# Mixture of experts after a graph layer: expert results added straight into the output by accumulating indirect transfers

**Trace summary.** The page is one execution under the profiler, slowest core; times in us unless marked ns, Lnnn a source line. Parts: engine busy times, 40 slices in busy tenths (PEclk is TensorE's granted clock), DMA queues, the critical chain, the costliest instruction groups (busy, mean ns, idle before and its releaser), DMA issues.

```text
span 2138.3 us, 38973 instructions
## 1 busy us (share of the span) xinstructions
PE 1796.0 (84%) x10770; PEld 1518.8 (71%) x10770; DVE 1046.4 (49%) x2315; ACT 839.9 (39%) x2352; POOL 1059.0 (50%) x1033
## 2 busy tenths in 40 slices
PE   5768899899887878777777857999999999999970
PEld 3555676677555666666666747999999999999970
DVE  5678887998578767544445893111111111111117
ACT  4511571177311555222223444444444444444430
POOL 2127777788777777777777601222222222222210
PEclk9989999999989899899998779999999999999995
DMA  5113333323333333333333432131231313313129
GB/s 170 66 61 100 92 93 100 100 84 87 99 100 102 91 90 90 99 104 98 100 100 100 142 105 72 37 120 59 95 120 37 118 36 120 120 35 119 37 67 319
DMA packets 97777, 207.70 MB, mean 97 GB/s; under 512 B 21090, under 2 KB 61450, under 8 KB 93572
## 3 DMA queue, kind: packets, MB, share of 16 engines
q0 software_dynamic: 47808, 130.61, 20.8%
q1 hardware_dynamic: 36360, 62.95, 8.9%
q10 hardware_dynamic: 13500, 12.83, 1.7%
HBM read 374.08 MB, written 33.14 MB: 190 GB/s over the span
## 4 chain that ended last, share of the span: by engine, by line
PE 49%; POOL 25%; issue 10%; DVE 10%; DMA 4%; ACT 1%; SPq 1%; DVEq 0%; ACTq 0%; POOLq 0%
POOL arena L487 25%; PE bank L1001 18%; PE bank L1013 17%; PE bank L949 7%; DMA arena<-ytab,arena 2%; PE bank L815 2%; DMA agg<-ztab 1%; PE bank L761 1%; PE bank L991 1%; DVE agg L1504 1%; SPq L337 1%; DMA gw<-in_gw2t 1%; PE bank L893 1%; DVE arena L1104 1%; DVE node L1620 1%
## 5 line engine op out<-in xcount | busy, mean ns | idle before, releaser
L487 POOL DMA_INDIRECT arena<-ytab,arena x784 | 834.7, 1065 | 259.0 <-issue 231.0
L949 PE MATMUL bank<-arena 128*128 x2368 | 656.4, 414 | 155.1 <-SPq L384 77.7
L949 PEld LDWEIGHTS bank<-arena 128*128 128x128 f32 x2368 | 453.6, 204 | 260.2 <-issue 201.6
L680 ACT ACTIVATE arena<-bank,agg 128x128 f32<-128x128 f32 x848 | 311.0, 368 | 376.0 <-PE bank L1001 318.4
L1001 PEld LDWEIGHTS bank<-arena,agg 128*128 128x128 f32 x3392 | 398.0, 193 | 6.4 <-DVE arena L1586 1.0
L1001 PE MATMUL bank<-arena,agg 128*128 128x128 f32 x3392 | 398.5, 276 | 0.6 <-DVE arena L1586 0.6
L1504 DVE TENSOR_TENSOR agg<-agg,bank 128x257 f32 x592 | 248.5, 420 | 278.4 <-PE bank L949 252.8
L1013 PE MATMUL bank<-agg,arena 128*128 128x256 f32 x1696 | 383.6, 379 | 0.0
L574 ACT ACTIVATE arena<-arena 128x1024 f32<-128x1024 f16 x148 | 156.4, 1057 | 532.3 <-DVE arena L1306 522.8
L1013 PEld LDWEIGHTS bank<-agg,arena 128*128 128x128 f32 x1696 | 314.0, 190 | 38.3
L500 POOL DMA_INDIRECT xn<-xtab,arena x106 | 102.9, 971 | 347.9 <-ACT arena L674 223.1
(11 more groups left out here) (219 smaller groups left out, 1305.9 us busy)
## 6 DMA issues: line engine op xcount, KB each, us to landing
agg<-in_w SPq DMA_DIRECT2D x212, 1024.0 KB
agg<-in_b SPq DMA_DIRECT2D x106, 128.0 KB
arena<-ytab,arena POOLq DMA_INDIRECT x784, 2.8
agg<-ztab SPq DMA_DIRECT2D x24, 512.0 KB, 11.4
xtab<-xn ACTq DMA_DIRECT2D x49, 128.0 KB, 2.0
ytab<-arena SPq DMA_DIRECT2D x12, 512.0 KB, 2.9
out<-node ACTq DMA_DIRECT2D x12, 512.0 KB
node<-in_x SPq DMA_DIRECT2D x6, 896.0 KB, 12.5
```

The costliest lines, as they stand in the source:

```text
L487: pool.indirect_dma_start(out=rows[:, v % RU, h, 0:D], out_offset=None, in_=ytab[:, :], in_offset=bass.IndirectOffsetOnAxis(ap=rowidx[g % ...
L680: act.activation(hT[:, m, :], bank[1 + m % 4][:, 0:T], ACT.Relu, bias=b1b[:, b, m:m + 1]).then_inc(s_fr, 1)
L949: mm = pe.matmul(bank[n % NPS][:, 0:W], onehot[n // QUAD % 2][:, n % QUAD, h, :], pair[:, h * W:(h + 1) * W], start=(h == 0), stop=(h == H ...
```

**Old kernel.**

| what | value |
|---|---|
| time, median of 3 runs | 2141.15 us (2139.07 to 2143.77) |
| profiled execution's own time | 2140.09 us |
| its span | 2138.3 us |
| granted TensorE clock, mean of the span | 0.934 |
| busy: PE, DVE, ACT, POOL | 84%, 49%, 39%, 50% |
| expert matmuls L1001 and L1013, busy | 398.5 us and 383.6 us |
| idle of L1001 and of L1013 before them | 0.6 us and 0.0 us |
| chain that ended last, by engine | PE 49%, POOL 25%, issue 10%, DVE 10%, DMA 4% |
| PE busy from 1600 to 2050 us | 450 of 450 us |
| PE busy from 2090 us to the end | 0 |

**Computes.**

```python
def gnn(x, W1, b1, W2, b2, dst, src):          # x is layernormed
    agg = segment_sum(x[src], dst); cnt = segment_sum(ones, dst)
    return x @ W1.T + b1 + (agg / maximum(cnt, 1)[:, None]) @ W2.T + b2

def ffn(x, Wg, bg, W1, b1, W2, b2):            # x is layernormed
    scores = x @ Wg.T + bg
    top, idx = top_k(scores, 2); p = softmax(top)
    combine = sum(p[..., None] * one_hot(idx, 8), axis=-2)
    out = 0
    for e in range(8):
        h = relu(x @ W1[e].T + b1[e])
        out = out + combine[:, e:e+1] * (h @ W2[e].T + b2[e])
    return out

h   = x + gnn(layernorm(x), ...)
out = h + ffn(layernorm(h), ...)
```

**Patch.**

`out` is first filled with h, block by block, by stores issued beside the last segments. The softmax weights are turned on TensorE and stored to a small table `ptab`; for each tile a third indirect transfer gathers the 128 weights. VectorE multiplies the tile's result by them after adding the bias, and the scatter adds it to `out` in memory. Since both rows of one node may lie in neighbouring tiles, a scatter waits until the one before has landed. Empty slots get an index out of bounds. The stage that read `ztab` back is gone.

Around this, the choice of experts works in four chunks of rows (21, 14, 7, 7) and not in seven blocks, ScalarE norms the last 14 rows and SyncE stores them, the self term lags by one step more, and the placements of the first group are issued within the linear stage to the end.

```diff
+CHUNK = [0, 21, 35, 42, 49]
+LATE = 35
+NOWHERE = 1 << 20
-    ztab = nc.dram_tensor("ztab", [K * NP + SLOTS, D], F32, kind="Internal").ap()
+    ptab = nc.dram_tensor("ptab", [K * NP, 1], F32, kind="Internal").ap()
...
 # SyncE
+            for t in range(LATE, NT):
+                sp.wait_ge(s_xn3, t - LATE + 1)
+                sp.dma_start(xt_v[t], xn[:, t % U, :]).then_inc(s_xst[t % U], 16)
...
+            sp.wait_ge(s_prow, 1)
+            sp.dma_start(ptab.rearrange("(c p) a -> c (p a)", p=P), prob_rows[0:COLS_E, :]).then_inc(s_ptab, 16)
...
             for b in range(2):
                 sp.wait_ge(s_sc2[b], 16 * TT * TILES // 2)
-            sp.wait_ge(s_fo, TILES)
-            for i in range(ZS):
-                b = i % ZB
-                if i >= ZB:
-                    sp.wait_ge(s_mix, (i - ZB + 1) * ZU)
-                for k in range(K):
-                    a = k * NP + i * ZU * P
-                    if i < ZS - 1:
-                        sp.dma_start(z[:, b, k], ztab[a:a + ZU * P, :].rearrange("(u p) d -> p u d", p=P)).then_inc(s_z[b], 16)
...
 # GpSimd
+            def fetch_weights(j, b):
+                pool.wait_ge(s_pst, j + 1)
+                pool.sem_inc(s_pass)
+                for n in range(TT):
+                    pool.indirect_dma_start(out=weight[:, b, n:n + 1], out_offset=None, in_=ptab[:, :],
+                                            in_offset=bass.IndirectOffsetOnAxis(ap=pstage[:, b, n:n + 1], axis=0)).then_inc(s_pg[b], 16)
 
-            def deliver(j, b):
+            def deliver(j, b, landed):
                 pool.wait_ge(s_sst, j + 1)
                 pool.wait_ge(s_fo, j + 1)
+                if landed is not None:
+                    pool.wait_ge(s_sc2[1 - b], 16 * TT * landed)
                 pool.sem_inc(s_pass)
                 for n in range(TT):
-                    pool.indirect_dma_start(out=ztab[:, :], out_offset=bass.IndirectOffsetOnAxis(ap=sstage[:, b, n:n + 1], axis=0),
-                                            in_=ysb[:, b, n, :], in_offset=None).then_inc(s_sc2[b], 16)
+                    pool.indirect_dma_start(out=out[:, :], out_offset=bass.IndirectOffsetOnAxis(ap=sstage[:, b, n:n + 1], axis=0),
+                                            in_=ysb[:, b, n, :], in_offset=None, bounds_check=N - 1, oob_is_err=False,
+                                            compute_op=ALU.add).then_inc(s_sc2[b], 16)
...
+            pool.wait_ge(s_out, 16 * (NB + 1))
...
+            with pool.Fori(1, TILES // 2 - 1) as i:
                 for b in range(2):
                     fetch(i * 2 + b + 2, b, True)
-                    deliver(i * 2 + b, b)
+                    deliver(i * 2 + b, b, i + b)
+                    fetch_weights(i * 2 + b + 2, b)
...
 # ScalarE
+            def kept(i):
+                a = i * U * P
+                full = U if i < NB - 1 else U - 1
+                act.wait_ge(s_h, (i + 1) * U)
+                act.dma_start(out[a:a + full * P, :].rearrange("(u p) d -> p u d", p=P), node[:, i * U:i * U + full, :]).then_inc(s_out, 16)
...
+            def normed_late(t):
+                i, u = t // U, t % U
+                act.wait_ge(s_rs2, i - LATE // U + 1)
+                act.wait_ge(s_xst[u], 16 * i)
+                act.activation(xn[:, u, :], row_of(t), ACT.Identity, bias=less_mean_scaled[:, t - LATE:t - LATE + 1], scale=rstd[:, t:t + 1]).then_inc(s_xn3, 1)
...
 # VectorE, in tail(r)
-                for at, do in enumerate((spread_out, scores, best_0, chosen_0, best_1, chosen_1, counted_tokens)):
+                for at, do in enumerate((spread_out, scores)):
...
+                for c in range(NCH):
+                    choices(c, r - 9 - CHUNK[c + 1])
-                if 0 <= r - 16 < NT:
+                if 0 <= r - 16 < LATE:
                     normed(r - 16)
...
 # VectorE, in copy_out(j, b, half, first)
                 v.tensor_tensor(ysb[:, b], bank[5 + b][:, 0:TT * D].rearrange("p (n d) -> p n d", d=D),
-                                b2b[:, b:b + 1, :].to_broadcast([P, TT, D]), ALU.add).then_inc(s_fo, 1)
+                                b2b[:, b:b + 1, :].to_broadcast([P, TT, D]), ALU.add).then_inc(s_fb, 1)
+                v.wait_ge(s_fb, j + 1)
+                v.wait_ge(s_pg[b], (half + 1) * 16 * TT)
+                v.tensor_scalar(ysb[:, b, 0], ysb[:, b, 0], weight[:, b, 0:1], None, ALU.mult).then_inc(s_fo, 1)
...
-            for i in range(ZS):
-                b = i % ZB
-                v.wait_ge(s_z[b], 16 * K * (i // ZB + 1))
-                for u in range(min(ZU, NT - i * ZU)):
-                    t = i * ZU + u
-                    lanes = P if t < NT - 1 else TAIL
-                    h = node[0:lanes, t, :]
-                    step(v.scalar_tensor_tensor(out=h, in0=z[0:lanes, b, 0, u], scalar=prob[0:lanes, 0, t:t + 1], in1=h, op0=ALU.mult, op1=ALU.add))
-                    v.scalar_tensor_tensor(out=h, in0=z[0:lanes, b, 1, u], scalar=prob[0:lanes, 1, t:t + 1], in1=h,
-                                           op0=ALU.mult, op1=ALU.add).then_inc(s_mix, 1)
```

More of the change, by code:

```diff
@@ L246, in gnn_moe @@
         prodx_ge = take(max(NT * E, TILES * E // 2))
[L247 to L250, removed]
+        score, prodx = (a.rearrange("p (t e) -> p t e", e=E) for a in (take(NT * E), prodx_ge[:, 0:NT * E]))
+        sel = [take(NT * E).rearrange("p (t e) -> p t e", e=E) for _ in range(2)]
+        both_of, incl_of = take(NT * E), take(NT * E)
+        fresh_of = take16(NT * E)
         top = take(K * NT).rearrange("p (k t) -> p k t", k=K)
         ex, chosen = take(NT), take(NT)
-        tot = take(NB * E).rearrange("p (i e) -> p i e", e=E)
-        below = take((NB + 1) * E).rearrange("p (i e) -> p i e", e=E)
+        tot = take(NCH * E).rearrange("p (i e) -> p i e", e=E)
+        below = take((NCH + 1) * E).rearrange("p (i e) -> p i e", e=E)
+        less_mean_scaled = take(NT - LATE)
         tokpos = take(K * NT).rearrange("p (k t) -> p k t", k=K)
@@ L262, in gnn_moe @@
         tiles_f, tiles_to, slot_of = take(E), take(E), take(E)
-        base = take(NB * E).rearrange("p (i e) -> p i e", e=E)
+        base = take(NCH * E).rearrange("p (i e) -> p i e", e=E)
         ge = prodx_ge.bitcast(F16)[:, 0:TILES * E].rearrange("p (j e) -> p j e", e=E)
@@ L269, in gnn_moe @@
         prob = take(K * NT).rearrange("p (k t) -> p k t", k=K)
-        gidx, sidx = take(SC, I32), take(SC, I32)
+        pidx, oidx = take(SC, I32), take(SC, I32)
+        gidx = take(SC, I32)
         texp = take(TILES, I32)
-        gstage, sstage = (take(2 * TT, I32).rearrange("p (b n) -> p b n", b=2) for _ in range(2))
+        gstage, sstage, pstage = (take(2 * TT, I32).rearrange("p (b n) -> p b n", b=2) for _ in range(3))
+        weight = take(2 * TT).rearrange("p (b n) -> p b n", b=2)
+        prob_rows = take(P)
         assert room[0] <= free_to, (room[0], free_to)
@@ L320, in gnn_moe @@
             "ffn_transposed", "ffn_xT", "ffn_hidden", "ffn_relu", "ffn_out", "ffn_biased"))
-        s_z, s_mix, s_out = [sem(f"z_in{b}") for b in range(ZB)], sem("mixed"), sem("out_stored")
+        s_prob, s_pT, s_prow, s_ptab = (sem(n) for n in ("weights_ready", "weights_turned", "weight_rows", "weights_stored"))
+        s_pst, s_pg, s_fb = sem("weights_staged"), [sem(f"weights_in{b}") for b in (0, 1)], sem("ffn_unweighted")
+        s_out = sem("h_stored")
         x_v = x[0:(NT - 1) * P, :].rearrange("(t p) d -> p t d", p=P)
@@ L501, in fetch @@
                                             in_offset=bass.IndirectOffsetOnAxis(ap=gstage[:, b, n:n + 1], axis=0)).then_inc(s_g2[b], 16)
-            def deliver(j, b):
+            def fetch_weights(j, b):
[5 more added lines that the diff above has]
+            def deliver(j, b, landed):
                 pool.wait_ge(s_sst, j + 1)
                 pool.wait_ge(s_fo, j + 1)
+                if landed is not None:
+                    pool.wait_ge(s_sc2[1 - b], 16 * TT * landed)
                 pool.sem_inc(s_pass)
                 for n in range(TT):
-                    pool.indirect_dma_start(out=ztab[:, :], out_offset=bass.IndirectOffsetOnAxis(ap=sstage[:, b, n:n + 1], axis=0),
-                                            in_=ysb[:, b, n, :], in_offset=None).then_inc(s_sc2[b], 16)
+                    pool.indirect_dma_start(out=out[:, :], out_offset=bass.IndirectOffsetOnAxis(ap=sstage[:, b, n:n + 1], axis=0),
+                                            in_=ysb[:, b, n, :], in_offset=None, bounds_check=N - 1, oob_is_err=False,
+                                            compute_op=ALU.add).then_inc(s_sc2[b], 16)
             fetch(0, 0, False)
             fetch(1, 1, False)
-            with pool.Fori(0, TILES // 2 - 1) as i:
+            pool.wait_ge(s_ptab, 16)
+            fetch_weights(0, 0)
+            fetch_weights(1, 1)
+            pool.wait_ge(s_out, 16 * (NB + 1))
+            for j in range(2):
+                fetch(j + 2, j, True)
+                deliver(j, j, j if j else None)
```

(108 more changed lines are left out.)

51 lines of the change are left out of this document (23 added, 28 removed).

**Outcome.** Run time went down by 2.6%.

The changed kernel takes 2085.77 us (median of 4 runs, 2079.06 to 2089.25) against 2141.28 us for the kernel before (median of 4). The ratio is 0.974, with a 95% interval of 0.971 to 0.977: 55.5 us, or 2.6%, less.

The account below looks back on a forecast made before the run. TensorE, busy without a gap in the expert stage, was taken as the bound. From 2141 us, 58 less at the end and 3 less ahead of the stage gave 2080 us, range 2069 to 2093.

Parts of the forecast that it names:

- The end: After the last tile: 61 us of combination stage go, a multiplication and slower accumulating scatter come, 58 us less.
- The stage should keep its length.: Expert stage: the new work hides under TensorE, at 7.24 us per tile, so no time is added.
- the 5.5 us that were allowed: Expert stage: an accumulating scatter landing within about 5.5 us is in time for the relu and costs nothing.
- The transfers of GpSimd: Expert stage: GpSimd issues three transfers of about 1 us each in 7.24 us, which fits.
- Ahead of the stage: Before the expert stage: 4 to 5 us less in routing, 1 to 3 us back for storing h, net about 3.
- The routing: Routing tail: about 11 norms of 0.35 to 0.41 us leave VectorE's chain, fewer steps choose experts, 4 to 5 us less.
- The strongest way to the other side: Expert stage: scatters landing in 8 us or more make tiles about 9 us, total about 2270 us; chance of slower 0.06.

**Why the total was right and some of its steps were not.**

**The main cause of the measured 55.5 us is the combination stage that is gone.** From the last bias step to the end it took 65.0 us before and 10.7 us after, 54.3 us less. The kernel before with this stage left out and h stored beside the last segments took 2089.3 us, 51.0 us less than with it, and its end came 10.8 us after the last bias step. With the accumulating scatter the end was no longer than with the plain one of that kernel, 10.7 against 10.8 us.

**The end.** The forecast was 58 us less: 0.6 us for the multiplication and 2 to 3 us more for an accumulating landing, and the span over when the last scatter has landed. It was 54.3 us. The landing was sized too large: the last scatter landed in 2.7 us, the median one in 3.9, where a plain one took 2.4. What was put at nothing is a closing behind it: the last scatter, issued at 2068.3, had landed at 2071.0, and the span ended at 2077.3, 6.2 us later. In the kernel before the last store was issued at 2133.6 and the span ended at 2138.3, so landing and closing together took 4.8 us there. Why the closing is longer behind an indirect transfer of GpSimd is open; with the plain scatter of the kernel without its stage it was 7.2 us.

**"The stage should keep its length."** This step failed. The expert stage became 16.4 us longer (776.9 against 760.5 us). In quiet tiles the reasoning held: a landing of 3.9 us is below the 5.5 us that were allowed, and TensorE kept 7.245 us per tile on average. But the median row was used for all tiles, and at the seven expert switches over 2 MB of weights for each of two buffers fill the DMA engines (busy share 0.89 against 0.27 in a quiet stretch). There a scatter took up to 9.2 us to land, ScalarE waited up to 7.1 us for it ahead of its relus, and TensorE waited 5.2 us in all for relus. A second path was not in the reasoning at all: the gather of the rows of the coming tile stands behind the scatter and the gather of the weights in GpSimd's order, and TensorE waited 7.9 us in all for its rows. The transfers of GpSimd were also put at about 1 us each, where the accumulating scatter kept it busy for 1.62 us. With all tiles on one expert's weights, the stage took 760.5 us and the kernel 2067.0 us, 22.2 us less than a control of 2089.2 us, which is the changed kernel timed again with two waits written differently.

A warning could be read in the trace of the kernel before, though not in the maximum of 12.3 us that the view of `ztab` gives: that is a read of 512 KB in the combination stage. For the scatters alone the view is

```profile
DMA to landing us min/median/max: 2.4/2.4/6.4
```

and its landings above 5.5 us, the bound of the forecast, all belong to tiles beside the seven switches. They cost the kernel before nothing, but left little room for a slower scatter.

**What makes the switches dearer.** Not the accumulation alone, and not the third transfer alone. Against 19.9 us lost in the control, 10.0 us were lost with a plain scatter, where TensorE's waits for gathered rows fell from 7.0 to 1.6 us, and 9.4 us without the gather of the weights. In the kernel before without its combination stage, which has neither of the two, nor the wait for the scatter before, nor the multiplication, 0.4 us were lost. Each loss is from one execution, and the same code lost 16.2 us in one and 19.9 in another, so the halves are rough, and how the rest divides between the two additions, the wait and the multiplication is not shown. At one switch the scatter that followed a late one was issued 1.7 us after the end of its multiplication, where 1.1 us is usual, so the wait held it back by some 0.6 us there. What that wait costs in all wasn't tried, since two scatters may add to the same row: the Trainium skill, page "DMA: Bandwidth & Descriptors", section "Rules for kernel authors", says that an accumulate reads its destination and writes it later, so that an addition landing in between is lost. No run here shows such a loss.

**Ahead of the stage.** Forecast were 3 us net: 4 to 5 us from fewer steps of VectorE in the routing tail, less 1 to 3 us for the stores of h. It was 23.1 us (11.5 + 3.4 + 8.2). The term that was missing is the start of the gathers, which came 11.5 us earlier (133.9 against 145.4). GpSimd issues the 784 gathers one behind the other for some 1,070 us, and waits only some 10 us of that for others, so such a start is carried on. The placements of the first group within the linear stage explain 8.0 us of it: with them put back, the first gather came at 144.6 and not at 136.6, and the total rose from 2089.2 to 2096.3 us, with intervals that overlap. The gathers themselves were 3.4 us shorter; kernels with the same gather code ranged from 1069.0 to 1074.5 us, so this is no effect of the change that is shown.

**The routing.** From the last gather to the first tile it was 8.2 us less, in a place that was not forecast. The forecast was that some 11 norms less would shorten the chain of VectorE that ends the routing tail. Those norms did go, but the tail behind the last segment didn't shrink: up to the first one-hot matrix of the tokens (the 0/1 matrices that place the tokens in their slots) it took 22.6 us before and 23.7 us after, since VectorE now stood idle in it, 2.21 us for the square roots of ScalarE and 1.38 us for TensorE:

```profile
1233.03 0.20 DVE L1415 RECIPROCAL rstd<-std 128x7 f32<-128x7 f32 x1 [2.21 <-ACT std L631]
...
1242.13 0.17 DVE L1583 TENSOR_SCALAR arena<-bank 128x8 int32<-128x8 f32 x1 [1.38 <-PE bank L1008]
```

What shrank is the time from the last gather to the last segment, 29.2 us before and 19.8 us after. All six kernels with the new routing have 19.8 to 21.4 us there, both with the old one 29.2 and 29.5 us. Whether the four chunks or the norms on ScalarE do this was not separated. The stores of h, added to the kernel before without its combination stage, made it 1.5 us longer from the last gather to the first tile (94.4 against 92.9).

So that the total came so near was luck, as the errors cancelled: 4 us too little saved at the end and 16 us lost in the stage, against 20 us more than forecast ahead of it. That holds for the profiled execution, the fastest of four; the median of 2085.8 us lies 5.8 us above the 2080 us forecast, within the range.

The strongest way to the other side, a scatter that takes 8 us or more for every tile, did not come about: the median landing was 3.9 us. Landings of 8 us or more came about only beside some of the switches, and the whole stage lost 16 us and not 190.

**What to carry to other kernels.**

A stage behind the bound one is worth its whole length if its work can hide under the bound stage, but price that hiding at the busiest moment of the stage and not at the median tile: here a transfer of 3.9 us took up to 9.2 us while weights were arriving, and the stage lost 16 us against the 54 us saved. Price every transfer that stands in the same engine's order, and not only the new one: here TensorE waited longer for a gather that was there before (7.9 us) than for what waited on the scatter (5.2 us). Where several small additions share the loss, each one taken out gives back a part (here about half each). When a maximum is read off a view, see first which transfers it covers. And count from where a chain starts: work that delays the first of a long row of back-to-back transfers is on the path; here the start moved by 8.0 us and the median time by 7.1 us, with intervals that overlap.

**What was not expected of the hardware.**

An accumulating indirect scatter of 128 rows of 1 KB kept GpSimd busy for 1.62 us, where the plain one with the same index check took 1.01 us, and landed in 3.9 against 2.5 us. In quiet tiles this difference cost nothing. Under the traffic of the weights both grew: the longest accumulating landing was 9.2 to 10.2 us in three kernels, the longest plain one 6.4 to 7.2 us. A gather of 128 single values of 4 bytes kept GpSimd busy for 0.99 us, as long as one of 128 rows of 1 KB (0.95 us), and taking it out cut the longest landing of the other scatters from 9.7 to 7.2 us. Last, the span went on for 5.8 to 7.5 us after the last indirect transfer had landed, in each of the seven kernels that end with one.
